# Scores ahead of the value fold, a bf16 bias product and another opening of the last attention in a four-layer kernel

**Profile.** One profiled execution on the slowest core, in us unless ns is written; L12 is line 12 of the kernel. 1 busy time (PEld: TensorE's weight loads), 2 busy tenths in 40 slices (PEclk: granted clock), 3 DMA queues, 4 the chain that ended last, 5 costly groups with the idle time before them and its releaser, 6 DMA issues.

```text
span 943.1 us, 13461 instructions
## 1 busy us (share of the span) xinstructions
PE 787.4 (83%) x4214; PEld 593.6 (63%) x4216; DVE 630.2 (67%) x1698; ACT 334.4 (35%) x622; POOL 283.0 (30%) x284
## 2 busy tenths in 40 slices
PE   7688988965788777589989799978999998779992
PEld 6455656653256656379978676635676675479971
DVE  3678889866997666555637775556757655566646
ACT  2422231225644662134544543312233221235530
POOL 1038113160001556614561111234001234205540
PEclk9998999997999999779999998889999998889995
DMA  8629950000001002247426000051000011224427
GB/s 284 123 92 385 313 187 0 1 1 1 0 1 34 1 0 86 95 122 248 137 80 223 1 1 1 1 179 34 1 1 12 35 45 47 89 58 143 134 85 255
DMA packets 55474, 83.30 MB, mean 88 GB/s; under 512 B 14688, under 2 KB 44384, under 8 KB 55136
## 3 DMA queue, kind: packets, MB, share of 16 engines
q1 hardware_dynamic: 48496, 63.52, 21.8%
q0 software_dynamic: 6912, 18.95, 5.6%
HBM read 61.41 MB, written 37.95 MB: 105 GB/s over the span
## 4 chain that ended last, share of the span: by engine, by line
PE 50%; DVE 24%; ACT 8%; DVEq 6%; issue 6%; DMA 3%; POOL 2%; SPq 0%; ACTq 0%; POOLq 0%
PE sh L701 12%; PE ob L701 12%; PE sh L1077 6%; PE ob L1077 6%; PE pt L669 4%; DVE sm L1801 2%; DVE x L2043 2%; DVE work L1805 2%; DVE work L1793 2%; DVE mx L1791 2%; ACT work L1340 2%; PE pt L701 2%; DVEq L1790 2%; DVE stats L1657 2%; PE pt L1069 2%
## 5 line engine op out<-in xcount | busy, mean ns | idle before, releaser
L701 PE MATMUL sh<-area,xnT 128*128 128x512 f32 (+1 forms) x384 | 138.2, 509 | 7.0 <-issue 4.5
L701 PE MATMUL ob<-area,work 128*128 128x256 f32 x512 | 116.3, 380 | 9.0 <-ACT work L1277 9.0
L534 POOL TENSOR_TENSOR rstd<-var,minush 128x4 f32<-128x4 f32 (+1 forms) x29 | 30.4, 1047 | 303.6 <-DVE var L1664 303.6
L701 PEld LDWEIGHTS ob<-area,work 128*128 128x128 f32 x512 | 96.7, 190 | 34.6 <-issue 22.8
L598 POOL DMA_INDIRECT yt<-xn,work x80 | 76.7, 959 | 122.5 <-ACT xn L1521 106.9
L701 PEld LDWEIGHTS sh<-area,xnT 128*128 128x128 f32 x384 | 64.3, 199 | 59.6 <-issue 56.4
L1340 ACT ACTIVATE work<-work 128x1024 f32<-128x1024 f32 x32 | 33.8, 1058 | 174.5 <-DVE work L1793 93.6
L589 POOL DMA_INDIRECT xg<-area,dest x64 | 63.9, 999 | 70.4 <-DVE dest L2035 53.0
L669 PE MATMUL pt<-ident,work 128*128 128x128 f32 (+1 forms) x292 | 41.9, 284 | 24.7 <-DVE work L1805 10.8
L701 PE MATMUL ob<-area 128*128 128x256 f32 (+1 forms) x152 | 45.2, 458 | 15.8 <-DVE area L2061 9.0
L669 PEld LDWEIGHTS pt<-ident,work 128*128 128x128 f32 (+1 forms) x292 | 33.8, 142 | 32.8 <-issue 14.4
(11 more groups left out here) (298 smaller groups left out, 1664.2 us busy)
## 6 DMA issues: line engine op xcount, KB each, us to landing
work<-xg SPq DMA_DIRECT2D x80, 129.0 KB, 2.3
area<-in_L_ffn_w SPq DMA_DIRECT2D x4, 2048.0 KB, 12.6
area<-yt SPq DMA_DIRECT2D x8, 1024.0 KB, 9.0
area<-in_L_xattn_Wq SPq DMA_DIRECT2D x2, 1024.0 KB, 9.7
x<-in_x SPq DMA_DIRECT2D x1, 2048.0 KB, 15.3
area<-in_L_xattn_Wo SPq DMA_DIRECT2D x2, 1024.0 KB, 16.0
area<-in_L_xattn_Wkv SPq DMA_DIRECT2D x2, 1024.0 KB, 6.3
out<-x SPq DMA_DIRECT2D x4, 512.0 KB, 2.9
```

The source lines that it names most:

```text
L534: pool.tensor_tensor(rstd[:, n], var[:, n], minush[:, n], ALU.pow).then_inc(given, 1)
L701: mm = pe.matmul(o, a, b, start=(k == 0), stop=(k == len(lhs) - 1))
```

**Timings so far.**

| what | value |
|---|---|
| time, median of 3 | 954.27 us (948.47 to 955.95) |
| profiled execution's own time | 944.84 us |
| its span | 943.1 us |
| TensorE busy | 787.4 us (83%) |
| VectorE busy | 630.2 us (67%) |
| ScalarE busy | 334.4 us (35%) |
| GpSimd busy | 283.0 us (30%) |
| chain that ended last | TensorE 50%, VectorE 24%, ScalarE 8% |

**Task.**

```
for layer in 0..3:
    x = x + tanh(g_xattn[layer]) * cross_attention[layer](norm(x), norm_or_plain(ctx), mask)
    x = x + tanh(g_ffn[layer])   * feed_forward[layer](norm(x))
# attention 0 and 3: 16 heads of 64; 0 has a mask, softmax(s) = exp(s - max) / sum
# attention 1 and 2: one head of 256
# feed-forward 0: gate/up/down in 8-bit quantised form; scales need the largest |weight| of a row
# feed-forward 1: mixture of 8 experts and a shared part
# feed-forward 2: one expert, x @ w_expert + b_expert, rows beyond an expert's capacity dropped
# feed-forward 3: mixture of 8 experts, top 2, and a shared part
```

**Patch.** In stage 0 the first two tiles' scores are made after the keys and before the values; the values follow behind. ScalarE's Exp takes the negated maximum as its bias and returns the sum, one head (64 columns) at a time; VectorE shifts in halves of 8 heads and no longer subtracts or sums. Scores are taken two tiles ahead. The row maxima of the quantised weights move from the fold into the attention. In stage 5 the f32 product of one row of ones with the bias becomes a bf16 product of 96 rows, three of which hold the bias in three bf16 parts. In stage 6 the value bias is added before stage 5 on VectorE, the first two scores no longer wait for it, the first expert weights are loaded once eight fold units are taken, and their rounded copies are made by ScalarE instead of GpSimd.

```diff
+        SCORES0, VALUES0, FOLDED0 = start_of("sh", 0) + 12, start_of("sh", 0) + 14, start_of("sh", 0) + 22
+
+        def score_fill(stage, u, j):
+
+            if stage == 0 and u == 0 and j < 2:
+                return SCORES0 + j, j
+            return Block(u).fill("sh", stage, j)
...
-            sp.wait_ge(f_taken, NFOLD)
+            sp.wait_ge(f_taken, 8)
+            load(raw1.rearrange("p (e n) -> p e n", e=2 * NE), rows(I["L3_ffn_w1"].rearrange("e d f -> (e d) f")), in_w6)
             sp.wait_ge(o_added, start_of("o", 6))
-            load(raw1.rearrange("p (e n) -> p e n", e=2 * NE), rows(I["L3_ffn_w1"].rearrange("e d f -> (e d) f")), in_w7)
             load(raw2.rearrange("p (e n) -> p e n", e=2 * NE), rows(I["L3_ffn_w2"].rearrange("e f d -> (e f) d")), in_w7)
...
-            pool.wait_ge(in_w7, 32)
             for b in range(NB):
                 q = slice(b * 1024, (b + 1) * 1024)
-                pool.tensor_copy(wB[:, 0, q], raw1[:, q])
-                pool.drain()
+                pool.wait_ge(raw_hi, b + 1)
                 rest(wB[:, 1, q], raw1[:, q], wB[:, 0, q], raw_split)
             block_rstd(7 * NB, 0)
...
+            def scores16(stage, u, j):
+                n, slot = score_fill(stage, u, j)
+                sh_slot(n)
+                for c in range(2):
+                    mm = product(sh[slot][:, c * 512:(c + 1) * 512],
+                                 [T(stage, Block(u))[:, k, j * P:(j + 1) * P] for k in range(KD)],
+                                 [keysA[:, (k * NB + u) * H * C + c * 512:(k * NB + u) * H * C + (c + 1) * 512]
+                                  for k in range(KD)])
+                    if stage == 0 and c == 0:
+                        mm.then_inc(scored_half, 1)
+                mm.then_inc(sh_full, 1)
...
+                first_norm_T(6, 1)
+                pe.wait_ge(pt_moved, 8)
+                pe.wait_ge(sh_taken, SCORES0)
+                scores16(0, 0, 0)
+                scores16(0, 0, 1)
+                n = VALUES0
...
                 if stage == 6:
+                    pe.wait_ge(sh_taken, start_of("sh", 6) + PRE["sh"][6])
+                    pe.wait_ge(f_taken, NFOLD)
+                    pe.wait_ge(pt_moved, start_of("pt", 6))
+                    scores16(6, 0, 0)
+                    scores16(6, 0, 1)
                     pe.wait_ge(fold_done, 1)
-                    pe.wait_ge(pt_moved, start_of("pt", 6))
-                scores(0, 0)
-                scores(0, 1)
+                else:
+                    pe.wait_ge(sh_taken, FOLDED0)
                 for b in straight:
                     for j in range(TB):
...
+            pe.wait_ge(bias_split, 1)
...
-                                     [T(5, b)[:, k, j * P:(j + 1) * P] for k in range(KD)] + [ones[0:1, :]],
-                                     [wexp[:, k * D:(k + 1) * D] for k in range(KD)] + [be2[0:1, :]])
+                                     [T(5, b)[:, k, j * P:(j + 1) * P] for k in range(KD)] + [onesb[0:96, :]],
+                                     [wexp[:, k * D:(k + 1) * D] for k in range(KD)] + [be2_parts[0:96, :]])
...
+            def exps0(i, first, last):
+
+                act.wait_ge(shifted[0], 2 * i + (2 if last > H // 2 else 1))
+                for h in range(first, last):
+                    p = prob[i % 2][:, h * C:(h + 1) * C]
+                    a = act.activation(p, p, ACT.Exp, bias=mx[:, i % 2, h:h + 1], accum_out=sm[:, i % 2, h:h + 1])
+                if last == H:
+                    a.then_inc(exped[0], 1)
...
+                first_norm_move(6, 0)
+                exps0(0, 0, H // 2)
+                exps0(0, H // 2, H)
                 for m in range(MI):
-                    n = n0 + 12 + m
+                    n = VALUES0 + m
...
+                    if m < 4:
+                        exps0(1, 4 * m, 4 * m + 4)
...
+            def attend0():
+                for b in straight:
+                    for j in range(TB):
+                        i = b.u * TB + j
+                        for half in range(2):
+                            n = prob_fill(0, i, half)
+                            move(n, n % 2, probT[:, half * 512:(half + 1) * 512])
+                        if i + 2 < NT:
+                            exps0(i + 2, 0, H // 2)
+                        if j == 1 and b.u + 1 < NB:
+                            norm_move(0, b, 4)
+                        if i + 2 < NT:
+                            exps0(i + 2, H // 2, H)
...
+                act.wait_ge(in_w6, 16)
+                for b in range(NB):
+                    q = slice(b * 1024, (b + 1) * 1024)
+                    act.copy(wB[:, 0, q], raw1[:, q]).then_inc(raw_hi, 1)
...
+            def shift0(i):
+
+                n, slot = score_fill(0, i // TB, i % TB)
+                for c in range(2):
+                    q = slice(c * 512, (c + 1) * 512)
+                    p = prob[i % 2][:, q]
+                    dve.wait_ge(*((scored_half, i + 1) if c == 0 else (sh_full, n + 1)))
+                    ins = dve.scalar_tensor_tensor(heads(p), mask[:, i, :].unsqueeze(1).broadcast_to([P, H // 2, C]), -FMAX,
+                                                   heads(sh[slot][:, q]), ALU.mult, ALU.add)
+                    if c == 1:
+                        ins.then_inc(sh_taken, 1)
+                    dve.drain()
+                    dve.tensor_reduce(mx[:, i % 2, c * H // 2:(c + 1) * H // 2], heads(p), AX.X, ALU.max,
+                                      negate=True).then_inc(shifted[0], 1)
+
+            def normalise0(i):
+                p = prob[i % 2]
+                dve.wait_ge(exped[0], i + 1)
+                dve.reciprocal(rsm[:, i % 2, :], sm[:, i % 2, :])
+                dve.drain()
+                dve.tensor_tensor(heads(p), heads(p), over_keys(rsm[:, i % 2, :]), ALU.mult).then_inc(prob_ready[0], 1)
+
+            def attend0():
+                for b in straight:
+                    for j in range(TB):
+                        i = b.u * TB + j
+                        pb = Block(b.u - 1)
+                        if i >= 1:
+                            add(Block((i - 1) // TB), 0, (i - 1) % TB, [(i - 1) % TB])
+                        if i + 2 < NT:
+                            shift0(i + 2)
+                        if i + 1 < NT:
+                            normalise0(i + 1)
+                        if i < 3:
+                            row_max(i)
+                        if i == 3:
+                            weight_scales()
+                        if b.u >= 1 and j == 0:
+                            norm_stats(pb)
+                        if b.u >= 1 and j == 1:
+                            extremes(pb)
+                        if i == 0:
+                            norm_next(0, straight[0], xn_free(0, straight[0], 5))
+                        if j == 3 and b.u + 2 < NB:
+                            norm_next(0, straight[b.u + 1], xn_free(0, straight[b.u + 1], 5))
+                add(straight[-1], 0, TB - 1, [TB - 1])
+                norm_stats(straight[-1])
+                extremes(straight[-1])
+
+            def attend6():
                 def shift(i):
 
...
-                    if stage == 0:
-                        dve.scalar_tensor_tensor(heads(p), mask[:, i, :].unsqueeze(1).broadcast_to([P, H, C]), -FMAX,
-                                                 heads(sh[slot][:, :]), ALU.mult, ALU.add).then_inc(sh_taken, 1)
-                        dve.drain()
-                        dve.tensor_reduce(mx[:, i % 2, :], heads(p), AX.X, ALU.max)
-                        dve.drain()
-                        dve.tensor_tensor(heads(p), heads(p), over_keys(mx[:, i % 2, :]), ALU.subtract).then_inc(shifted[stage], 1)
-                    else:
...
-                    dve.wait_ge(exped[stage], i + 1)
+                    dve.wait_ge(exped[6], i + 1)
                     dve.tensor_reduce(sm[:, i % 2, :], heads(p), AX.X, ALU.add)
...
+            def bias_parts():
+
+                dve.memset(be2_parts[:, :], 0.0)
+                for r, before in ((0, 0), (32, 1), (64, 2)):
+                    row, part = be2[r:r + 1, :], be2_parts[r:r + 1, :]
+                    for _ in range(before):
+                        dve.drain()
+                        dve.tensor_copy(part, row)
+                        dve.drain()
+                        dve.tensor_tensor(row, row, part, ALU.subtract)
+                    dve.drain()
+                    ins = dve.tensor_copy(part, row)
+                ins.then_inc(bias_split, 1)
...
-                            10: row_masks, 13: lambda: first_stats(straight[2]), 14: lambda: row_max(0),
-                            15: lambda: row_max(1), 16: lambda: row_max(2), 17: weight_scales,
-                            18: lambda: first_stats(straight[3])})
-            attend16(0)
+                            10: row_masks, 12: lambda: normalise0(0), 13: lambda: first_stats(straight[2]),
```

(107 more changed lines are left out.)

**After the run.** The kernel now needs 3.6% less time.

| | before | after |
|---|---|---|
| time, median | 953.74 us (948.47 to 955.95, 4 runs) | 918.26 us (917.57 to 919.18, 4 runs) |
| profiled execution | 944.84 us, span 943.1 us | 917.57 us, span 915.8 us |

The ratio is 0.9636, with a 95% interval from 0.9596 to 0.9677: 35.5 us less by the medians. The two profiled executions differ by only 27.3 us, since the profiled one of before was about 9 us under its median. What follows explains those 27.3 us; the other 8 have no trace.

A forecast was written before the change was run, and what follows sets the result against it. The prediction took no single engine to set the first attention's pace before the change, and TensorE to bound it after. Its terms, 19 + 4 + 7 = 30 us, took 954 to 924 us, range 908 to 941.

The forecast's parts named there:

- Stage 0 becomes bound by TensorE: First attention: without VectorE's subtraction and sum, TensorE's 133.16 us over 16 tiles, 8.3 a tile, becomes the bound.
- ScalarE's 16 small Exp a tile: First attention: one Exp starts every 0.34 us, 16 take 5.4, with two PSUM copies about 6.6 us per tile.
- 19 us in stage 0: First attention: TensorE's idle 18.2 us mostly goes and two tiles of scores move into the value fold; 19 us off the path.
- two tiles of scores (7.4 us): Scores at 3.69 us a tile move into the value fold, whose idle time is 4.6 us of 20.70.
- 4 us for the bias product: Capacity router's stage: bias is four of 12 records, about 1.1 us a pair, 8.7 in all; bf16 saves 4 us.
- 7 us for the opening: Last attention's opening: earlier value bias and weight copies on ScalarE return about 7 us.
- GpSimd's remaining subtractions: Last attention: these run earlier and take back some of the opening's gain; no size given.
- The slower case, about 965 us: PSUM copies wait behind a tile's Exps in ScalarE's queue: 10 us a tile, not 9.4; chance of any slower result 0.03.

The follow-up runs named there:

- the kernel beside it that had the new softmax: The changed kernel with the first two tiles' scores, shifts and Exps behind the value fold, run on the same chip: 916.70 us, ratio 0.9678.
- the second: Profile of the unmodified changed kernel run once more, on a second chip: 913.77 us median, ratio 0.9571; 200.20 us in the stretch "1-3".

**Why the prediction was right, and where it missed.**

The prediction said 924 us, 908 to 941; measured were 918.26. The main cause of the gain is stage 0: a tile went from 8.7 to 7.8 us since VectorE's serial softmax left the chain (whether by the work moved to ScalarE or by running two tiles ahead, no run separates), and with stage 0 alone put back as before the kernel took 930.93 us, 14.2 us more than the kernel beside it that had the new softmax. The second cause is the f32 bias product, 12.0 us in its stage; for the kernel it was 8.8 against one that also made its first scores later. Third is the opening of the last attention, 7.4 us.

- **Stage 0 becomes bound by TensorE: right.** The forecast was that ScalarE's 16 small Exp a tile fit under TensorE's work. They start every 0.33 us in the trace after, and ScalarE is busy 94.36 of 125.02 us there, TensorE 121.38. The pace came out at 7.8 us a tile, not at the 8.3 of the forecast, which had counted the first two tiles' scores in the same stretch.
- **19 us in stage 0: too much.** Measured are 14.4 us in the tiles and -0.7 at their start, 13.7 together. Two things fell short. The step that failed is that two tiles of scores (7.4 us) moved into the value fold would come off the path. The fold's end is what the loop waits for, and ahead of the values the scores and ScalarE's Exps pushed that end back, from about 61 us with late scores to about 70 at full clock and 74 in the first profile. With the scores behind the values again the first transposes came at 72.82 us and the kernel took 916.70 us: no loss that these runs resolve. The other is a slower clock, which the forecast didn't have: with the same code in stage 0, transposes began at 74.98 us where the mean granted clock from 40 to 75 us was 0.81, and at 71.01 us where it was 1.00. That is 4 us of the 5 that are missing. At the same mean clock (0.95) early scores came 1.6 us ahead of late ones. What sets the clock off isn't shown.
- **4 us for the bias product: mis-sized.** It was priced as four of 12 equal records, with half of it kept as a discount. In truth the product of one f32 row is dearer than that: from start to start its two records took 0.63 us, and the four of the product it is added to 1.04 to 1.06 us, where they took 0.87 to 0.95 beside a bf16 or a 96-row product. With the f32 row alone put back, stage 5 took 51.68 instead of 39.66 us. A pair of expert products went from 3.28 to 2.06 us, 9.8 us over the stage. The other 2.2 are a stretch at half clock (mean 0.94 with the row, 1.00 in the changed kernel), and before the change such stretches took 3.0 us more (mean 0.88). What sets them off isn't shown: with the opening alone undone one came with the bf16 product too (mean 0.96). 96 rows of f32 gave 2.70 us a pair, so one row and f32 share the cost about evenly. The Trainium skill, TensorE: Matmul & The Clock Gate, "Why this matters for your kernels", says that a single product over 32 rows takes as long as one over 128. No run here compares these two; for one f32 row against 96 the traces show 0.58 us more a pair.
- **Nothing was priced for making the bf16 parts: a miss.** They hold VectorE for 4 us where stage 3's first expert needs it. TensorE waited 1.29 us there in the changed kernel, 3.19 with the scores made late, and 0.34 with the f32 row back, so the parts cost about 1 to 3 us. They need not be worth it: with the bias in f32 over 96 rows, and no bf16 parts, the kernel took 909.40 us, the fastest of the study, though stage 5 was 6.1 us longer. Between profiles of the same code single parts scatter by 4 to 6 us, so which of the two is better for the whole kernel isn't settled. Nothing was priced for stages 1 to 3 either: they took 3.7 us more in the first profile and 7.3 in the second, most of it without a cause that the traces show.
- **7 us for the opening: right.** With the old opening alone the kernel took 921.16 instead of 913.77 us, 7.4 us more (5.9 in the trace, from the last expert product to the third tile's transposes). Part of it is that GpSimd's work on the expert weights no longer lies beside VectorE's normalisations: in the changed kernel it ends at about 612.7 us and they start at 617.74 (1.37 us for four, 4.26 with the old opening). As forecast, GpSimd's remaining subtractions take some back: one scaling of the softmax ran 2.98 us beside them instead of 1.23.
- **The slower case, about 965 us, didn't come.** The copies of a tile do wait behind Exps in ScalarE's queue, but the next scores product (3.44 us) covers that. In stage 0's tiles the chain has ScalarE only at three tiles (0.59 us each) and behind the last scores (5.41 us of Exp and two pairs of copies).
- **The sum came close partly by luck.** Stage 0 was priced 5 us too high and the bias product 5 to 8 us too low, and the two cancel. 30 us were forecast, 27.3 lie between the two profiles, 35.5 between the medians. The profiled execution of before was 9 us under its median, and what the other executions lost is in no trace.

**What to carry to other kernels.**

When an attention's softmax is a chain on one engine, give the engine that idles the sums and the subtraction, even at 16 small instructions a tile, and get two tiles ahead; here the two together brought the pace down to that of the products. Work moved ahead of a fold gains only if the fold itself isn't what the loop waits for. A bias added by a product of one f32 row can cost more than its share of the records: 96 rows instead of one took 0.58 us off a pair of 3.28, bf16 another 0.64. Make bf16 parts where no engine waits for them, and measure the plain f32 product over more rows beside them.

**What the runs showed of the hardware.**

- An Exp of 64 columns with its read-out starts every 0.33 us, though the profile gives 335 ns for the Exp and 188 for the read-out: in a row they overlap.
- The same f32 product of 256 columns cost 0.3 us more with one row than with 96 (3.28 against 2.70 us for a pair).
- A scaling of 128x1024 f32 on VectorE took 2.98 us instead of 1.23 while GpSimd subtracted 128x1024 tiles (four in 11.24 us). The Trainium skill, SBUF — State Buffer, "SBUF: two separate sides", says that VectorE and GpSimd share a pair of ports as an exclusive lock, which also holds for a VectorE instruction with two SBUF inputs; the trace agrees in that this instruction, with two SBUF inputs, was held up (2.98 against 1.23 us).
- TensorE's granted clock differed between profiles of the same code: from 40 to 75 us its mean was 0.81, 0.90, 0.90, 0.95 and 1.00 in five of them, and the first transposes came at 74.98, 72.62, 72.85, 71.22 and 71.01 us. With the f32 row back it was 0.68 and then 0.50 in a stretch of stage 5 (561.84 to 570.25 us), though TensorE had been at work without a gap since 555.62 us. No run shows the cause.
- VectorE stood idle on issue for 0.6 us in one profile and for 5.8 to 17 us in the seven others, in the same routing of stage 3. The profile names no cause.
